# A two-layer graph network: empty slots carry an index one past the last node, and both layers' gathers skip them

## The edit

The spare tables get one row more, filled with zeros. The row that is used to fill empty slots carries N = 3125 in the place of `col`. The gathers of both layers get a bounds check: N - 1, so that index N transfers nothing and the old content of the buffer stays, but N in the first turn of each ring, so that the buffers are once filled with finite numbers.

```diff
--- before.py
+++ after.py
@@ -123,8 +123,8 @@
     assert NS < SKIP and N < NT * P and QUADS % 8 == 0 and NT % 5 == 0 and NT % 4 == 1
 
     rec_dram = nc.dram_tensor("sorted_edges", [NS + NT * GE, REC], F32, kind="Internal").ap()
-    kvx_dram = nc.dram_tensor("node_kvx", [N, KVX], F32, kind="Internal").ap()
-    row1_dram = nc.dram_tensor("node_row1", [N, ROW1], F32, kind="Internal").ap()
+    kvx_dram = nc.dram_tensor("node_kvx", [N + 1, KVX], F32, kind="Internal").ap()
+    row1_dram = nc.dram_tensor("node_row1", [N + 1, ROW1], F32, kind="Internal").ap()
 
     with ExitStack() as ctx:
         def sb(name, shape, dt=F32):
@@ -378,6 +378,10 @@
             sp.dma_start(rec_dram[MINUSED * GE:NS, :].rearrange("(g p j) n -> p g (j n)", p=P, j=GJ),
                          zrows[:, :].unsqueeze(1).to_broadcast([P, NG - MINUSED, GJ * REC])).then_inc(s("zeroed"), 16)
 
+            sp.dma_start(kvx_dram[N:N + 1, 0:GJ * REC], zrows[0:1, :]).then_inc(s("zeroed"), 16)
+            sp.dma_start(kvx_dram[N:N + 1, GJ * REC:KVX], zrows[0:1, 0:KVX - GJ * REC]).then_inc(s("zeroed"), 16)
+            sp.dma_start(row1_dram[N:N + 1, :], zrows[0:1, 0:ROW1]).then_inc(s("zeroed"), 16)
+
 
             def load_rbf(st):
                 if not st.first(2):
@@ -466,7 +470,10 @@
                       allow_small_or_imprecise_dtypes=True).then_inc(s("iota"), 1)
             pool.memset(ones[:, :], 1.0).then_inc(s("const"), 1)
             pool.memset(gt_i[:, :], 0).then_inc(s("gt_fill"), 1)
-            pool.memset(zrows[:, :], 0.0).then_inc(s("const"), 1)
+            pool.memset(zrows[:, :], 0.0).then_inc(s("zrows"), 1)
+            pool.wait_ge(s("zrows"), 1)
+            alone(pool)
+            pool.memset(zrows.rearrange("p (j n) -> p j n", n=REC)[:, :, H + 2:H + 3], float(N)).then_inc(s("const"), 1)
             pool.memset(meta_in[:, :, :], 0.0).then_inc(s("const"), 1)
 
 
@@ -499,7 +506,7 @@
             pool.memset(acc0[:, :, :], 0.0).then_inc(s("acc0_zero"), 1)
 
 
-            pool.wait_ge(s("zeroed"), 16 * (NT + 1))
+            pool.wait_ge(s("zeroed"), 16 * (NT + 4))
 
             def scatter(st):
                 st = st.back(2)
@@ -522,6 +529,10 @@
             for r in range(8):
                 pool.wait_ge(s(f"scattered{r}"), 16 * 4 * (QUADS // 8))
 
+            def last_row(st, ring):
+
+                return N if st.first(ring) else N - 1
+
             def gather0(st):
                 pool.wait_ge(s("idxB_ready"), st.n + 1)
                 if not st.first(8):
@@ -531,7 +542,8 @@
                 for j in range(GJ):
                     pool.indirect_dma_start(
                         kvx_g(st)[:, j, :], None, kvx_dram[:, :],
-                        bass.IndirectOffsetOnAxis(ap=idxB[:, st.slot(8), j:j + 1], axis=0)).then_inc(
+                        bass.IndirectOffsetOnAxis(ap=idxB[:, st.slot(8), j:j + 1], axis=0),
+                        bounds_check=last_row(st, 8), oob_is_err=False).then_inc(
                             s(f"kvx_in{st.slot(8)}"), 16)
 
             run(pool, NG, 8, 0, gather0)
@@ -574,7 +586,8 @@
                 for j in range(GJ):
                     pool.indirect_dma_start(
                         row1_g[:, st.slot(16), j, :], None, row1_dram[:, :],
-                        bass.IndirectOffsetOnAxis(ap=idxC[:, batch(st).slot(4), st.u % BG, j:j + 1], axis=0)).then_inc(
+                        bass.IndirectOffsetOnAxis(ap=idxC[:, batch(st).slot(4), st.u % BG, j:j + 1], axis=0),
+                        bounds_check=last_row(st, 16), oob_is_err=False).then_inc(
                             rows_in(st.slot(16)), 16)
 
             run(pool, NG, 16, 0, gather1)
```

## The program it belongs to

```python
h = jnp.maximum(_layernorm(x, axis=-1), 0.0)
x = x + _L0_gnn_ref(h, edge_index, edge_attr_64, edge_weight, ...)
h = jnp.maximum(_layernorm(x, axis=-1), 0.0)
x = x + _L1_gnn_ref(h, L1_gnn_W, L1_gnn_a_l, L1_gnn_a_r, src, dst)

# layer 0
w_phys = (jax.nn.silu(rbf @ w1 + b1) @ w2 + b2) * cutoff[:, None]
msg_phys = xn[col] * w_phys
q_e, k_e, v_e = (Q[row], K[col], V[col])
scores = jnp.sum(q_e * k_e, axis=-1) / np.sqrt(HD)
scores = scores * cutoff[:, None]
attn = jax.nn.softmax(scores, axis=1)
msg_attn = (attn[..., None] * v_e).reshape(-1, H)
aggr = jax.ops.segment_sum(msg_phys + gate * msg_attn, row, num_segments=n)
return x + aggr @ wo + bo

# layer 1
e = h_l[row] + h_r[col]
e = jnp.where(e > 0, e, ALPHA * e)
ex = jnp.exp(e - m[row])          # m: the largest e of the row
att = ex / (denom[row] + 1e-16)
out = jax.ops.segment_sum(att[:, :, None] * h[col], row, num_segments=n)
```

## Baseline

| | |
|---|---|
| time, median of 3 | 2450.12 us (2446.22 to 2458.9) |
| time of the profiled execution | 2449.37 us |
| its span | 2447.0 us |
| busy | PE 85%, VectorE 74%, ScalarE 61%, GpSimd 59% |
| gathers of layer 0 | 464 issues, 3 KB a row |
| gathers of layer 1 | 464 issues |
| DMA traffic | 413.85 MB |

### One profiled run, no edit

One profiled execution on the slowest core, in us unless ns is written; L12 is line 12 of the kernel. 1 busy time (PEld: TensorE's weight loads), 2 busy tenths in 40 slices (PEclk: granted clock), 3 DMA queues, 4 the chain that ended last, 5 costly groups with the idle time before them and its releaser, 6 DMA issues.

```text
span 2447.0 us, 46244 instructions
## 1 busy us (share of the span) xinstructions
PE 2081.6 (85%) x10682; PEld 1564.7 (64%) x10683; DVE 1817.4 (74%) x4269; ACT 1485.7 (61%) x5784; POOL 1446.4 (59%) x1468
## 2 busy tenths in 40 slices
PE   0589999999947898898888898848999999999993
PEld 0247777777736777677776776625666666666662
DVE  8993333333327899999999999776888778888886
ACT  2125666666627777777777777446666656666650
POOL 4446777777776555555555555136666656666640
PEclk9999999999978999999999999978999889999995
DMA  7143333333329899999999999023333333333351
GB/s 232 76 190 109 131 130 130 130 138 130 121 92 336 296 308 306 311 301 309 303 302 309 310 306 289 14 68 104 87 89 89 85 82 85 87 88 88 84 66 53
DMA packets 153333, 413.85 MB, mean 169 GB/s; under 512 B 40848, under 2 KB 53045, under 8 KB 153282
## 3 DMA queue, kind: packets, MB, share of 16 engines
q0 software_dynamic: 79360, 301.93, 39.0%
q1 hardware_dynamic: 73922, 111.33, 14.0%
HBM read 328.69 MB, written 84.60 MB: 169 GB/s over the span
## 4 chain that ended last, share of the span: by engine, by line
PE 47%; DVE 21%; DMA 11%; issue 10%; ACT 5%; DVEq 3%; POOL 2%; SPq 0%; ACTq 0%; POOLq 0%
PE ps L1317 15%; DMA arena<-sorted_edges 8%; PE ps L1467 7%; PE ps L1303 5%; PE ps L1455 4%; PE ps L1439 3%; DVE gmx L1178 3%; PE ps L1442 3%; DVE arena L1016 2%; DVE sc L1030 2%; DVE arena L1023 2%; PE ps L1350 2%; PE ps L1424 2%; PE ps L1353 2%; DVE work L888 1%
## 5 line engine op out<-in xcount | busy, mean ns | idle before, releaser
L575 POOL DMA_INDIRECT arena<-node_row,idxC x464 | 463.5, 999 | 274.3 <-DVE arena L1207 140.6
L512 POOL DMA_INDIRECT sorted_edges<-work,idxA x416 | 412.5, 991 | 137.0 <-issue 134.2
L1317 PE MATMUL ps<-w_sb,arena 128*128 128x256 f32 x1664 | 386.7, 385 | 0.0
L987 DVE TENSOR_TENSOR work<-ps,b_bc 128x512 f32<-128x512 f32 x208 | 144.0, 692 | 323.1 <-PE ps L1317 323.1
L1317 PEld LDWEIGHTS ps<-w_sb,arena 128*128 128x128 f32 x1664 | 307.6, 190 | 71.9 <-issue 34.2
L532 POOL DMA_INDIRECT work<-node_kvx,idxB x232 | 234.4, 1010 | 167.0 <-issue 48.5
L532 POOL DMA_INDIRECT arena<-node_kvx,idxB x232 | 230.1, 992 | 163.0 <-issue 51.5
L1467 PE MATMUL ps<-arena,hq 128*128 128x260 f32 x928 | 276.7, 424 | 36.3 <-DVE work L1173 36.3
L644 ACT ACTIVATE work<-work 128x256 f32<-128x256 f32 x416 | 188.7, 500 | 189.9 <-DVE work L987 189.9
L1178 DVE TENSOR_REDUCE gmx<-ps 128x4 f32<-128x1024 f32 x232 | 282.9, 1219 | 26.3 <-PE ps L1442 26.3
L1350 PE MATMUL ps<-arena,work 128*128 128x256 f32 x928 | 252.1, 395 | 57.7 <-issue 38.6
(11 more groups left out here) (185 smaller groups left out, 4335.9 us busy)
## 6 DMA issues: line engine op xcount, KB each, us to landing
arena<-sorted_edges SPq DMA_DIRECT2D x232, 260.0 KB, 5.0
arena<-in_edge_attr SPq DMA_DIRECT2D x25, 512.0 KB, 3.7
node_kvx<-arena SPq DMA_DIRECT2D x24, 384.0 KB, 2.3
arena<-node_row,idxC POOLq DMA_INDIRECT x464, 2.8
sorted_edges<-work,idxA POOLq DMA_INDIRECT x416, 2.4
sorted_edges<-arena SPq DMA_DIRECT2D x25, 260.0 KB, 2.1
sorted_edges<-arena SPq DMA_DIRECT2D x1, 6240.0 KB, 20.8
arena<-node_kvx,idxB POOLq DMA_INDIRECT x232, 5.3
```

Source lines behind the costliest of these rows:

```text
L512: pool.indirect_dma_start(rec_dram[:, :], bass.IndirectOffsetOnAxis(ap=idxA[:, st.slot(8), c:c + 1], axis=0), recA[:, st.slot(8), c, :], N ...
L575: pool.indirect_dma_start(row1_g[:, st.slot(16), j, :], None, row1_dram[:, :], bass.IndirectOffsetOnAxis(ap=idxC[:, batch(st).slot(4), st. ...
L1317: ins = pe.matmul(ps[:, 5 + t, half * H:(half + 1) * H], hidT[:, r, m, half, t * P:(t + 1) * P], w2_sb[:, m, :], start=m == 0, stop=m == 1)
```

## Expected

Layer 0 was taken as near balance (DMA share 0.92, VectorE 94%, TensorE 89%), VectorE's work leaving little slack; layer 1 gave 0. Gains of 8 + 3 - 1 = 10 us gave 2440 us, range 2425 to 2451.

## Measured

Run time stayed within half a per cent, down by 0.25%.

The changed kernel takes 2445.18 us (median, 2439.57 to 2450.01) beside 2452.25 us for the kernel before (2443.44 to 2458.9): 0.9975 of the time, 95% interval 0.9966 to 0.9984. That is 6 us of 2452 by the ratio and 7 by the medians, a real gain and a small one, within 0.5%. The prediction had 2440 us, with a range of 2425 to 2451.

The account below looks back on a forecast made before the run.

Parts of the forecast that it names:

- Layer 1 gives nothing: Layer 1: skipped transfers gain 0, since its DMA share is 0.32 while TensorE is busy 188.65 of 200 us.
- GpSimd's work does not shrink: GpSimd, both layers: it still issues every gather and the scatter; only transfers go.
- a check is free: GpSimd's gathers: a bounds check adds nothing, as the checked scatter costs 991 ns an issue against 999 and 1010.
- The forecast's way to the slow side: Layer 0's gathers: check lengthens each by 0.1 us without slack, costing some 10 us beyond the gain, ending at 2460 us.
- 8 us from lighter traffic in the middle of layer 0: Layer 0's 220 groups with edges: some 4% less traffic shortens the sorted-edges load, 196 us of chain, by 8 us.
- 3 us from the 12 empty groups at the end: Layer 0's last 12 groups: all gathers vanish, loads shorten; VectorE's work allows perhaps 0.25 us a group, 3 us.
- 1 us for the new stores: Kernel start: the small fill and three small stores cost 0 to 1 us, entered as 1 in the sum.

## Review

### Why the prediction was right in size, and where its sum was wrong

**What causes the gain.** Skipping the gathers of empty slots gains 6 us of 2452 (ratio 0.9975, 0.9966 to 0.9984), and it gains it in layer 0: with the skipping in layer 0 alone the ratio was 0.997 (0.995 to 0.999), with it in layer 1 alone 1.0006 (0.9988 to 1.0024). By the traces about 4 us of it lie at the end of the layer: its last 24 groups, 12 of them wholly empty, took 79.2 to 81.9 us in three traces where the empty slots all read one row (the kernel before, the one with skipping in layer 1 alone, the one with the check but nothing skipped), and 76.6 to 77.5 us in four where they are skipped. Averages differ by 4 us; the kernel before and the changed one, a trace each, by 1.7. It is small because layer 0's pace hangs on transfers and on the engines' work at once. With nearly all of layer 0's gathered rows left out, not a tenth of them, the kernel was only 8 us faster (2442.25 against 2450.56 us).

**Layer 1 gives nothing: right.** It has a DMA share of 0.32 and a TensorE that is busy 189 of 200 us. The kernel with skipping in layer 1 alone bears that out: 1.0006 (0.9988 to 1.0024), within about 0.2%.

**GpSimd's work does not shrink: right; that a check is free: wrong.** The forecast compared a scatter that had a check (991 ns) with gathers that had none (999 and 1010 ns). Those are different instructions. The median gather of layer 0 went from 949 to 998 ns, and it did so too when the check was there and nothing was skipped. That run took 1.0005 of the time (0.9985 to 1.0025), so the 49 ns do not show in the time, though some microseconds are not excluded. The forecast's way to the slow side, a check that costs 10 us beyond the gain, did not come about, although its first half, the longer gather, did, at half the size. Its price did not follow from its terms either: 0.1 us on each of layer 0's 464 gathers, with no slack, would be 46 us.

**8 us from lighter traffic in the middle of layer 0: the step that failed.** The forecast took the time that the load of sorted edges spends on the chain, 8% of the span or 196 us, and scaled it by the 4% of traffic that goes. The chain did change as if that were right: the load's share fell to 6%. The pace did not: 2,033 matmuls from 900 to 1400 us before, 2,033 after. From the 9th to the 209th group six traces with all bytes moving took 682.6 to 691.7 us, 687.0 on average, and three with the tiles' empty slots skipped 686.4 to 690.1, 688.4 on average: no gain is visible where 8 us had been forecast. Time on a chain is not time that can be taken off; here another chain of nearly the same length stood beside it. When nearly all gather transfers of the layer went, the load left the chain of the stretch from 900 to 1400 us, where it had been 24.6%, and VectorE and TensorE filled the same time: 2,062 matmuls in place of 2,033, no more than another trace had with all bytes moving. That both sides hold the pace is shown by three timed kernels: with half the columns of VectorE's sum over products, 9 us less; with the transfers gone, 8 us less; with both, 62 us less (2388.19 against 2450.59 us). Each had hidden the other.

**3 us from the 12 empty groups at the end, less 1 us for the new stores: the 3 about right by the traces, the 1 not seen.** The forecast let the loads of sorted edges, up to 6.90 us long on the chain, become shorter. From 1480 to 1530 us ScalarE had waited 10.3 us for these loads, and after the change its largest wait was for VectorE. The last 24 groups show 4 us, as said above. The times alone do not settle it. With the 12 groups taken out of both kernels they took 2365.98 and 2365.21 us, a difference of 0.8 us, but five executions of one of them lie 17 us apart. With skipping in the last 24 groups alone the ratio was 0.9991 (0.9975 to 1.0007), less than the whole gain by its middle, and no proof either way. The stores at the start left no mark: the first sum over products began at 746.4 us before and at 745.6 after.

**What the forecast did not see.** All empty slots named the same row. When each gather of the kernel was made to read row 0, with the bytes unchanged, the kernel took 171 us more (1.0693, 1.0664 to 1.0722), and layer 1's transfers kept the DMA engines 100% busy at 81 GB/s, where they had been 32% busy. With the empty slots spread over 256 rows and nothing skipped, the last 24 groups took 76.6 us, as with skipping, where the kernel before took 79.2. That version's time was 0.9986 (0.9969 to 1.0003), and its trace is a single one, of its fastest execution. So part of the gain, perhaps most of that at the end, may come from no longer reading one row over and over. How much is open.

**Open, too,** is where the rest of the 6 us lies, beside the 4 us at the end: one trace's middle of layer 0 differs from the next by up to 9 us, more than the whole effect. The forecast's sum was 8 + 3 - 1 = 10 us. With no visible gain in place of the 8, and the 1 not seen, it would have been 3 us or 2447. That 2445.18 us came within 5 us of the 2440 forecast is therefore partly luck: the forecast was right for layer 1 and about right for the end, but its largest term did not show.

The Trainium skill, DMA: Bandwidth & Descriptors, section "Issuing engines are not separate DMA queues", says that DMAs started by any engine run on the same 16 DMA engines and interleave. The traces are in line with it: SyncE's load of 260 KB landed after 5.1 us beside GpSimd's gathers (kernel before, 1000 to 1100 us), and after 2.6 us in the same stretch where these moved nothing and VectorE had the short sum.

### What to carry to other kernels

A share of the chain of waits says where the time passed, not what its removal gives; before a cost is scaled by such a share, count what the next engine needs for the same stretch. Here, with the DMA engines at 0.92 and VectorE at 94%, either alone gave little (8 and 9 us) and both together much (62 us). Fill entries of an index list should not all name one row: spread them, or skip them. In this kernel, where a tenth of the slots is empty, skipping them was worth 6 us; one row for every slot cost 171. And the work for padding is mostly not its bytes: the 12 empty groups cost 85 us (2450.56 to 2365.98 us with 220 groups, which is enough for these inputs alone), against 6 us for skipping their rows and all others. What would pay here is a loop that ends at the last filled group.

### What the runs showed of the hardware

- One row read by all: in layer 1, with rows of 270 floats (not 272, as the description of the kernel has it), 12.4 us from issue to landing of a gather in place of 2.8 us, and a full DMA share at 81 GB/s in place of 0.32 at 84. The kernel took 1.0693 of the time, not the 1.00 to 1.02 that I had expected, and two thirds of the loss lie in layer 0: its pace fell from 2,033 to 1,800 matmuls in 500 us.
- A bounds check costs an indirect gather 49 ns on GpSimd (949 to 998 ns), whether rows are skipped or not.
- Skipped rows keep their packets: 79,360 in the q0 queue before and after, with 276.09 MB in place of 301.93. With nearly all of layer 0's rows skipped, q0's 4,577 packets from 1000 to 1100 us carried 0.04 MB. The page's HBM line stays at 328.69 MB even with nearly all gathers of layer 0 skipped and 231.35 MB moved in all.
- The first one-row store of the change, issued right behind the 6,240 KB fill, held SyncE's queue for 11.23 us. Nothing waited for it, as SyncE's next stores of the stage began at 99.2 us, and at 99.0 before:

```profile
L381 SPq DMA_DIRECT2D node_kvx<-arena x1: 11234/11234/11234, 31.2 to 31.2; - x1
```
